# Nine taps of a convolution moved to TensorE as fp32 products with diagonal weights

## What was changed

In the second half, taps 7 to 15 go to TensorE. For each tap and channel group a 128x128 matrix with the tap's weights on its diagonal is the stationary operand, and the shifted slice of x3 is the moving one; nine fp32 products add up in PSUM. GpSimd builds the 18 diagonals in nine instructions (identity times the tap's column), queued ahead of its first `pr_mid` of the second half, as soon as the first qk product is done. VectorE keeps taps 0 to 6 and adds the PSUM part to each channel group. ScalarE's products and GpSimd's adds are gone.

```diff
-    ACT_TAPS = 5
-    products, conv_rest = sb("t_products", [P, ACT_TAPS, 2, B, T]), sb("t_conv_rest", [P, 2, B, T])
+    PE_TAPS = 9
+    diagonal = sb("t_diagonal", [P, PE_TAPS, 2, P])
...
             for u in range(1, UNITS, 2):
                 yield slots["pr_mid", u]
+                if u == 1:
+                    pool.wait_ge(qk_done, 8 * half + 1)
+                    for n in range(PE_TAPS):
+                        tap = TAPS - PE_TAPS + n
+                        nc.gpsimd.tensor_tensor(diagonal[:, n], ident_f[:].unsqueeze(1).broadcast_to([P, 2, P]),
+                                                taps[:, :, tap:tap + 1].broadcast_to([P, 2, P]), ALU.mult)\
+                            .then_inc(diagonal_ready, 1)
...
-            pool.wait_ge(product_ready, 2)
-            nc.gpsimd.tensor_tensor(conv_rest[:], products[:, 0], products[:, 1], ALU.add).then_inc(conv_rest_ready, 1)
-            for n in range(2, ACT_TAPS):
...
-                nc.gpsimd.tensor_tensor(conv_rest[:], conv_rest[:], products[:, n], ALU.add).then_inc(conv_rest_ready, 1)
...
         mm.then_inc(proj_done, 1)
+        if half == 1:
+            pe.wait_ge(diagonal_ready, PE_TAPS)
+            for c in range(2):
+                pe.wait_ge(x3_ready, 2 * half + c + 1)
+                for n in range(PE_TAPS):
+                    at = half * T + TAPS - PE_TAPS + n
+                    mm = nc.tensor.matmul(place(ps, half, "part", c)[:, 0:N], diagonal[:, n, c], x3[:, c, :, at:at + T],
+                                          start=n == 0, stop=n == PE_TAPS - 1)
+                mm.then_inc(part_done, 1)
         yield slots["x3_turned"]
...
-                    product = nc.scalar.activation(products[:, n, c], x3[:, c, :, half * T + tap:half * T + tap + T], ACT.Copy,
-                                                   scale=taps[:, c, tap:tap + 1])
...
-        for tap in range(TAPS if half == 0 else TAPS - ACT_TAPS):
+        for tap in range(TAPS if half == 0 else TAPS - PE_TAPS):
...
-            dve.wait_ge(conv_rest_ready, ACT_TAPS - 1)
-            TT(conv[:], conv[:], conv_rest[:], AD).then_inc(conv_ready, 1)
+            for c in range(2):
+                dve.wait_ge(conv_ready, 4 * TAPS - 2 * PE_TAPS - 1 + c)
+                dve.wait_ge(part_done, c + 1)
+                TT(conv[:, c], conv[:, c], place(ps, half, "part", c)[:, 0:N].rearrange("p (b t) -> p b t", b=B), AD)\
+                    .then_inc(conv_ready, 1)
```

More of the change, by code:

```diff
@@ L1992, in last_layers @@
     proj_done, x3_ready, conv_ready = sem("t_proj_done"), sem("t_x3_ready"), sem("t_conv_ready")
-    constants_ready, product_ready = sem("t_constants_ready"), sem("t_product_ready")
-    conv_rest_ready = sem("t_conv_rest_ready")
+    constants_ready, diagonal_ready = sem("t_constants_ready"), sem("t_diagonal_ready")
+    part_done = sem("t_part_done")
     x_half_ready, x3_turned = sem("f_x_half_ready"), sem("f_x3_turned")
@@ L2008, in last_layers @@
     ALONE = {"sizes": 7, "qk": 0, "v": 4, "scores": 0, "o": 6, "y": 4, "proj": 5, "x3": 7, "conv": 6, "xq": 4,
-             "gate_up": 0, "hq": 5, "down": 0}
+             "part": 2, "gate_up": 0, "hq": 5, "down": 0}
     def place(ps, half, name, n=0):
@@ L2055, in gpsimd @@
         if half == 1:
-            pool.wait_ge(product_ready, 2)
-            nc.gpsimd.tensor_tensor(conv_rest[:], products[:, 0], products[:, 1], ALU.add).then_inc(conv_rest_ready, 1)
-            for n in range(2, ACT_TAPS):
-                pool.wait_ge(product_ready, n + 1)
-                pool.wait_ge(conv_rest_ready, n - 1)
-                nc.gpsimd.tensor_tensor(conv_rest[:], conv_rest[:], products[:, n], ALU.add).then_inc(conv_rest_ready, 1)
             pool.wait_ge(gate_up_ready, GATE_PARTS * half + 3)
@@ L2183, in tensor @@
         else:
-            pe.wait_ge(conv_ready, 4 * TAPS - 2 * ACT_TAPS + 1)
+            pe.wait_ge(conv_ready, 4 * TAPS - 2 * PE_TAPS + 2)
         for c in range(2):
@@ L2267, in scalar @@
         nc.scalar.activation(x_half[:], x3[:, :, :, PAD + half * T:PAD + (half + 1) * T], ACT.Copy).then_inc(x_half_ready, 1)
[L2268 to L2272, removed]
-                    product = nc.scalar.activation(products[:, n, c], x3[:, c, :, half * T + tap:half * T + tap + T], ACT.Copy,
-                                                   scale=taps[:, c, tap:tap + 1])
-                product.then_inc(product_ready, 1)
         yield slots["x_t"]
@@ L2405, in vector @@
         if half == 1:
-            dve.wait_ge(conv_ready, 4 * TAPS - 2 * ACT_TAPS)
-            dve.wait_ge(conv_rest_ready, ACT_TAPS - 1)
-            TT(conv[:], conv[:], conv_rest[:], AD).then_inc(conv_ready, 1)
+            for c in range(2):
[3 more added lines that the diff above has]
+                    .then_inc(conv_ready, 1)
         turned = place(ps, half, "conv")[:, 0:D]
```

## The program it belongs to

```
y = conv_general_dilated(x, w, window_strides=(1,), padding=[(K - 1, 0)], feature_group_count=C)   # K = 16, C = 256
x = x + ffn(y)        # ffn rounds each row of y to 127 levels of the row's maximum
```

## The kernel as it stood

| | |
|---|---|
| median of 3 runs | 717.61 us (717.2 to 718.58) |
| profiled execution, its own time | 717.48 us |
| its span, slowest core (core 7) | 715.7 us |
| spans of cores 0 to 6 | 714.0, 714.5, 714.4, 714.0, 711.3, 713.4, 714.5 us |
| TensorE busy on core 7 | 599.9 us (84%), 15970 products |
| VectorE, GpSimd, ScalarE busy on core 7 | 557.9, 358.0, 295.0 us |

### Its profile

The page is one execution under the profiler, slowest core; times in us unless marked ns, Lnnn a source line. Parts: engine busy times, 40 slices in busy tenths (PEclk is TensorE's granted clock), DMA queues, the critical chain, the costliest instruction groups (busy, mean ns, idle before and its releaser), DMA issues.

```text
span 715.7 us, 41996 instructions; the slowest of 8 cores (711.3 to 715.7 us)
## 1 busy us (share of the span) xinstructions
PE 599.9 (84%) x15970; PEld 518.1 (72%) x15970; DVE 557.9 (78%) x3871; ACT 295.0 (41%) x1644; POOL 358.0 (50%) x1482
## 2 busy tenths in 40 slices
PE   7899764689989899888888899999999888988823
PEld 3346443678888888888777888888888888887721
DVE  4564748899888988887777788878878999887645
ACT  2455342344646346534434444433334443433221
POOL 4579774545544544554454554444445545451140
PEclk9999755555555555555555555555555555555555
DMA  6940000000000000000000000000000000000000
GB/s 158 310 125 2 1 1 2 4 5 5 5 5 5 4 5 5 5 4 5 5 4 5 5 5 5 5 4 5 3 5 5 4 5 5 3 5 11 2 0 7
DMA packets 4733, 13.47 MB, mean 19 GB/s; under 512 B 946, under 2 KB 2290, under 8 KB 4404
## 3 DMA queue, kind: packets, MB, share of 16 engines
q1 hardware_dynamic: 4384, 10.60, 5.1%
q10 hardware_dynamic: 148, 0.20, 0.1%
HBM read 10.54 MB, written 0.26 MB: 15 GB/s over the span
## 4 chain that ended last, share of the span: by engine, by line
DVE 33%; PE 28%; ACT 14%; issue 8%; POOL 2%; DVEq 0%; POOLq 0%
PE s_ps L1483 12%; ACT r_th L1378 8%; DVE r_rec L1706 8%; DVE r_rec L1695 7%; PE s_ps L1502 5%; DVE r_th_mid L1681 4%; DVE r_rec L1687 4%; ACT r_sq L1381 3%; DVE c_diff L1754 2%; PE s_ps L1572 2%; PE s_ps L2145 2%; PE s_ps L1611 2%; ACT c_n L1446 2%; PE s_ps L1473 1%; DVE c_n_in L1749 1%
## 5 line engine op out<-in xcount | busy, mean ns | idle before, releaser
L1483 PE MATMUL s_ps<-r_th,w_c_mid 128*128 128x2 bf16 x2048 | 177.7, 170 | 56.1 <-ACT r_th L1378 55.3
L1378 ACT ACTIVATE r_th<-r_rec 128x4 f32<-128x4 f32 x512 | 105.1, 205 | 248.4 <-DVE r_rec L1706 244.5
L1483 PEld LDWEIGHTS s_ps<-r_th,w_c_mid 128*128 128x128 bf16 x2048 | 136.5, 104 | 84.9 <-ACT r_th L1378 77.6
L1325 POOL TENSOR_TENSOR r_scaled<-r_coef,r_rec 128x8 f32<-128x8 f32 x512 | 102.2, 200 | 173.9 <-DVE r_rec L1695 89.5
L1483 PE MATMUL s_ps<-r_th,w_c_hi 128*128 128x2 bf16 x2048 | 166.9, 165 | 0.0
L1502 PE MATMUL s_ps<-hidden,w_hh_hi 128*128 128x2 bf16 x1536 | 145.6, 165 | 3.1 <-DVE hidden L1731 3.1
L1338 POOL TENSOR_TENSOR r_rec<-r_scaled,r_rec 128x8 f32<-128x8 f32 x512 | 104.5, 204 | 84.6 <-POOL r_scaled L1325 19.7
L1502 PE MATMUL s_ps<-hidden,w_hh_mid 128*128 128x2 bf16 x1536 | 145.3, 165 | 0.0
L1483 PEld LDWEIGHTS s_ps<-r_th,w_c_hi 128*128 128x128 bf16 x2048 | 142.0, 107 | 0.3
L1502 PE MATMUL s_ps<-c_h_mid,w_hh_hi 128*128 128x2 bf16 x1536 | 134.7, 165 | 0.0
L1483 PE MATMUL s_ps<-r_th_mid,w_c_hi 128*128 128x2 bf16 x2048 | 126.8, 166 | 0.5 <-DVE r_th_mid L1681 0.2
(11 more groups left out here) (343 smaller groups left out, 1555.0 us busy)
## 6 DMA issues: line engine op xcount, KB each, us to landing
l_w<-in_w_gate_up SPq DMA_DIRECT2D x1, 1408.0 KB, 18.8
g_w_f<-in_gate_w SPq DMA_DIRECT2D x1, 768.0 KB, 7.9
g_w_f<-in_up_w SPq DMA_DIRECT2D x1, 768.0 KB, 9.9
g_w_f<-in_down_w SPq DMA_DIRECT2D x1, 768.0 KB, 11.8
g_ih<-in_w_ih SPq DMA_DIRECT2D x1, 768.0 KB, 13.5
c_w<-in_w_hh SPq DMA_DIRECT2D x1, 768.0 KB, 15.0
l_qkv<-in_w_qkv SPq DMA_DIRECT2D x1, 768.0 KB, 21.1
l_w<-in_w_down SPq DMA_DIRECT2D x1, 704.0 KB, 20.4
```

The source lines that it names most:

```text
L1325: TT(scaled[:], coef[:, i], h_i, ALU.mult).then_inc(scaled_ready, 1)
L1378: nc.scalar.activation(th[:], q, ACT.Tanh).then_inc(tanh_ready, 1)
L1483: return nc.tensor.matmul(out[:, n * B:(n + 1) * B], w[:, m, n * P:(n + 1) * P], x[:, m], start=False, stop=True, skip_group_check=True)
```

## On the chip

Run time stayed within half a per cent, down by 0.43%.

The changed kernel takes 714.58 us (median of 4 runs, 714.33 to 714.96), the kernel before 718.07 beside it (717.20 to 718.58): a ratio of 0.9957, 95% interval 0.9944 to 0.9969. The profiled execution took 714.42 us.

The account below looks back on a forecast made before the run. Bound: the convolution chain on a core where GpSimd is shut out. Start 688.60 + stretch 8.55 + rest (715.7 − 699.29) + (717.48 − 715.7) = 715.34, or 715.5 us on the median's scale; range 713.9 to 718.5.

Parts of the forecast that it names:

- The bound: Second half's convolution: the slowest core is one where VectorE shuts GpSimd out, 10.85 us there against 9.50 when sharing.
- the contest: At the convolution: VectorE and GpSimd each read two SBUF operands and block each other; GpSimd's first add took 4.66 us.
- The burst: On TensorE: 18 fp32 products as 36 records, 0.21 us apart at 1.2 GHz, loads hidden, 7.8 us without a gap.
- the stretch: From the first x3 write (L2390) to the row maximum's start (L2413): 10.85 us before, forecast 8.55.
- rival 4: On TensorE: weight loads are not hidden, so the records take 19.4 instead of 7.7 us, total 728; chance 2%.
- The clock: On TensorE: a rise to 2.4 GHz 6 us after the burst's start on the least lucky late core, total 715.5 us.
- Rival 1: On TensorE: no clock rise on the slowest core, 716.5 us, no change that can be told; chance 20%.
- The range's early end: On TensorE: the clock rises after 2.8 us on every core, 2.57 us saved, total 713.9 us.
- the last term: From the row maximum to the span's end, 699.29 to 715.7, taken unchanged from the earlier profile as 16.41 us.
- The diagonals: On GpSimd: nine instructions of 0.72 us from 667.05, ending at 673.5, hidden before its first pr_mid at 674.95.
- Rival 3: On GpSimd: the broadcast makes the nine dearer; at 1.39 us each pr_mid comes 4.6 us late, total 720.1; chance 9%.
- Rival 2: Before attention: GpSimd's nine hold up VectorE's small scaling, values come 2.0 us later, total 717.5, no change; chance 12%.

## Review

### Why the prediction was right, and where it was short

*The bound* was read rightly: the run without GpSimd's adds shows that the contest was worth 1.9 us on a core that takes turns and 3.2 us on one where GpSimd is shut out. In that profile of before two cores were shut out, in the profile of before with the added products four. That the slowest is usually one of them was an assumption; it held in both, and two profiles don't prove it.

*The burst.* Predicted 36 records, 0.21 us apart at 1.2 GHz and 0.11 at 2.4, with loads hidden. Measured 27 in 5.77 us at 1.2 GHz, and, with unread products, 36 in 4.25 at 2.4. The first began 0.50 us into the stretch (predicted 0.39), a join took 0.29 (0.35). (By the terms of its own sum the burst at 1.2 GHz is 8.04 us and not the 7.8 that the paragraph on the clock names; nothing hangs on it.) The burst's loads fill all rows and hid all the same: 36 of them lie within the 7.18 us of the 36 records, so rival 4 fell. The Trainium skill (TensorE: Matmul & The Clock Gate, Part 3) says in its list of what overlaps that a weight load overlaps products in flight only for other row groups, though the mechanism above the list also names a background weight buffer. The measurement decides against the rule of the list here.

*The clock.* I took a rise 6 us after the burst's start on the least lucky core: it was between 5.8 and 6.2 on core 6. The stretch, predicted 8.55, was 8.61, and that it came so near is in part luck: the burst ended 7.68 us into the stretch where the sum has 7.40, and the turn of the result came up for it, with 0.48 us to the maximum at 2.4 GHz where the sum has 0.72 at 1.2. Rival 1 (no rise) fell on all eight cores. The range's early end, 2.8 us, was what core 7 had.

*What was short* is the last term, 699.29 to 715.7, taken over as 16.41 us from the profile of before. It measured 712.6 − 696.84 = 15.76: the clock that the burst had raised stayed up for the turn of the rounded rows and at least the first gate and up products. VectorE began on the first of them 2.98 us after the maximum in place of 3.40; on core 6 L2209 took 1.37 us in place of 2.53. I priced the clock inside the burst and not behind it: 0.65 us, of which 0.61 show in the tail and the rest is the rounding of the spans. The other 0.37 us is a start at 688.23 in place of 688.60, which the change does not set: the scan on core 6 ended that much earlier in this execution. Both together, less 0.06 for the stretch, are the difference between the predicted span of 713.56 and the 712.6 measured. The gain missed by more than the time (3.5 us against 2.1) because the median of the kernel before went from 717.61 to 718.07 with its fourth run.

*The diagonals.* 0.72 us each were predicted and 0.62 measured, so the broadcast operand cost nothing extra. Rival 3 fell by the row of GpSimd's 2.67 us wait, and the run with 18 of them shows what it would have cost. Rival 2 fell by the row of VectorE's scaling: it was held up by 0.02 us on core 6, by 0.15 at most on that profile's other cores, and by 0.5 on one core of a later run with the same diagonals. On the three cores whose clock had risen by the values that showed as 0.04 us on the way to the x3 write (21.50 against 21.46), on the others as nothing.

*The taps moved* beyond five were no gain in themselves, as long as nothing warmed TensorE ahead of the burst. Nine, seven and five gave the same time: on a late-rising core each tap taken off TensorE is 0.85 us less at 1.2 GHz (four records of 0.213), but the shorter burst gets little or nothing from the rise and loses the warm tail.

### What to carry to other kernels

When two engines that each read two SBUF operands stand in the last chain, price the stretch with one of them silent before looking for a faster engine: here that alone was worth the change (the run with GpSimd silent left four taps out, so it prices the contest and is no kernel to keep). When work moves to TensorE behind an idle stretch, read the granted clock at the place where it will run and in the products behind it; unread products in the idle time were worth as much as the change itself, once the change had put a TensorE burst on the path. And a price of zero needs its cover measured: GpSimd had 2.67 us to spare behind the diagonals, and nine of them too many (5.7 us more) took back everything.

### What the hardware showed that was not expected

The same instructions fell into two modes. In the kernel before, VectorE's 20 multiply-adds took either 5.33 us with GpSimd's first add stretched from 0.72 to 4.65 (cores 4 and 7), or 7.21 with GpSimd's adds running beside them (the other six), and nothing in between. With twelve multiply-adds it was 3.23 with an add of 2.55, or 5.13. The Trainium skill (GPSIMD Engine Reference, 1. Specifications) names contention with VectorE's instructions that have two SBUF inputs; the rows agree, and add that it comes in these two forms. What decides which stays open.

On core 6 of the changed kernel the clock after the burst stayed at 2.4 GHz through an idle gap of 1.75 us (the wait for the rounded rows) and was back at 1.2 GHz by the last turns, which follow 5.52 us of idle time. The idle gap alone does not decide it. Behind a gap of the same 1.75 us the clock fell within the gate and up products on the three cores that rose early (1.72 to 1.92 us for L2209, the tail still 12.80 to 12.82), and ahead of them on core 5 with seven taps. On cores that ran the same kernel in the same execution the rise came some 3 or some 6 us into the burst; which cores are late differs from one execution to the next. What decides the rise and the fall stays open.
